# Linear attention with the key sums of both batches first, eight blocks as one sequence, and the halves of the last norms' sums added on GpSimd

### What is the reference?

```python
q, k, v = (src @ Wq + bq), (src @ Wk + bk), (src @ Wv + bv)   # each (b, s, 16, 64)
Q = elu(q) + 1.0
K = elu(k) + 1.0
KV = einsum('bshd,bshm->bhdm', K, v)                # sum over the tokens of a batch
Z = 1.0 / (einsum('bshd,bhd->bsh', Q, K.sum(axis=1)) + EPS)
o = einsum('bshd,bhdm,bsh->bshm', Q, KV, Z).reshape(b, s, H * DH)
x = layer_norm(src + (o @ Wo + bo), g1, be1)
y = gelu(x @ W1 + b1) @ W2 + b2
attn = layer_norm(x + y, g2, be2)                   # tail norm, part 0
x = layernorm(src + attn)                           # tail norm, part 1
```

### Which lines change?

The sums over keys of both batches are made first (`kv` and `ksum` get a batch index), and one pass, `all_blocks`, walks the eight blocks, with the look-ahead and the tail norms carried across the batch boundary. In the tail norms GpSimd adds the two channel halves of `zt` and of `square`, and TensorE does one matmul on each sum instead of two. The places of these matmuls in TensorE's program move: the variance of part 0 from behind the third to behind the fourth hidden chunk of the feed forward; the mean of part 1 from ahead of the second product to behind its third chunk, and its variance from behind the second to behind the sixth. Tiles that only the key sums use are freed before the blocks, and `zt`, `yt` and the two sum tiles are allocated after them.

```diff
@@ class Norm
-    def __init__(self, nc, ctx, name, ones, centred=True):
+    def __init__(self, nc, ctx, name, ones, centred=True, folded=False):
...
+        if folded:
+            self.z_sum_ready, self.square_sum_ready = sem("z_sum_ready"), sem("square_sum_ready")
+        if folded is True:
+            self.sums_in(ctx)
...
+    def sums_in(self, scope):
+        self.z_sum, self.square_sum = (scope.enter_context(self.nc.sbuf_tensor(f"{self.name}_{part}", [P, BLK], F32)) for part in ("z_sum", "square_sum"))
...
+    def pool_sum(self, pool, n, z, z_ready):
+        pool.wait_ge(z_ready, n + 1 + START)
+        pool.wait_ge(self.mean_ready, n + START)
+        self.nc.gpsimd.tensor_tensor(self.z_sum[:], z[:, 0], z[:, 1], ALU.add).then_inc(self.z_sum_ready, 1)
+
+    def pool_square(self, pool, n):
+        pool.wait_ge(self.square_ready, n + 1 + START)
+        pool.wait_ge(self.var_ready, n + START)
+        self.nc.gpsimd.tensor_tensor(self.square_sum[:], self.square[:, 0], self.square[:, 1], ALU.add).then_inc(self.square_sum_ready, 1)
+
+    def tensor_mean_of_sum(self, pe, n, mean_psum):
+        pe.wait_ge(self.z_sum_ready, n + 1 + START)
+        self.nc.tensor.matmul(mean_psum, self.ones[:], self.z_sum[:], start=True, stop=True).then_inc(self.mean_ready, 1)
+
+    def tensor_var_of_sum(self, pe, n, var_psum):
+        pe.wait_ge(self.square_sum_ready, n + 1 + START)
+        self.nc.tensor.matmul(var_psum, self.ones[:], self.square_sum[:], start=True, stop=True).then_inc(self.var_ready, 1)
@@ linear_attention
-        kv, ksum = sb("kv", [P, HP, P]), sb("ksum", [P, HP, 32])
+        kv, ksum = sb("kv", [P, NB, HP, P]), sb("ksum", [P, NB, HP, 32])
...
-        norm, tail = Norm(nc, ctx, "l0_norm", ones), Norm(nc, ctx, "l0_tail", ones)
+        norm, tail = Norm(nc, ctx, "l0_norm", ones), Norm(nc, ctx, "l0_tail", ones, folded="later")
...
-        def block_pass(b):
+        def all_blocks():
...
-                first_n, last_n = NBLK * b, NBLK * b + NBLK - 1
+                first_n, last_n = 0, NB * NBLK - 1
+
+                def batch(n):
+                    return n // NBLK
...
                                 if n > first_n and m == 0:
-                                    tail.tensor_mean(pe, zt, t_ready, 2 * n - 1, mean_ps[:])
-                                if n > first_n and m == 2:
-                                    tail.tensor_var(pe, 2 * n - 2, var_ps[:])
-                            if n > first_n:
-                                tail.tensor_mean(pe, zt, t_ready, 2 * n, mean_ps[:])
+                                    tail.tensor_mean_of_sum(pe, 2 * n - 2, mean_ps[:])
+                                if n > first_n and m == 3:
+                                    tail.tensor_var_of_sum(pe, 2 * n - 2, var_ps[:])
...
                             for f in range(KF):
...
-                                if n > first_n and f == 1:
-                                    tail.tensor_var(pe, 2 * n - 1, var_ps[:])
+                                if n > first_n and f == 2:
+                                    tail.tensor_mean_of_sum(pe, 2 * n - 1, mean_ps[:])
+                                if n > first_n and f == 5:
+                                    tail.tensor_var_of_sum(pe, 2 * n - 1, var_ps[:])
...
                         for part in range(2):
-                            tail.tensor(pe, 2 * last_n + part, zt, t_ready, 2 * last_n + part + 1, mean_ps[:], var_ps[:])
+                            tail.tensor_mean_of_sum(pe, 2 * last_n + part, mean_ps[:])
+                            tail.tensor_var_of_sum(pe, 2 * last_n + part, var_ps[:])
+
+                    @block.gpsimd
+                    def _(pool):
+                        for i in range(2 * last_n + 2):
+                            tail.pool_sum(pool, i, zt, t_ready)
+                            tail.pool_square(pool, i)
...
-                                if n > first_n and m == 2:
+                                if n > first_n and m == 3:
                                     nc.scalar.preload_act_table(ACT.Sqrt)
                                     tail.scalar_std(act, 2 * n - 2, var_ps[:])
...
-        for b in range(NB):
-            kv_pass(b)
-            block_pass(b)
+            for b in range(NB):
+                kv_pass(b, x_tile, k_raw, k_exp, k_elu, v_one, zeros)
+        all_blocks()
```

More of the change, by code:

```diff
@@ L180, in linear_attention @@
         bo, b2, g1, be1, g2, be2 = (cols[:, 16 + 2 * j:18 + 2 * j] for j in range(6))
-        zeros = sb("zeros", [P, BLK])
         gather, pick = sb("head_gather", [P, HP, H]), sb("head_pick", [P, HP, P])
         GROUPS = [slice(32 * c, 32 * c + 32) for c in range(4)]
-        x_tile = sb("x_tile", [P, 2, KD, P])
-        k_raw, k_exp, k_elu = sb("k_raw", [P, FF]), sb("k_exp", [P, FF]), sb("k_elu", [P, FF])
-        v_one = sb("v_one", [P, H, DH + 1])
         HEADS = (slice(0, DH), slice(DH, 2 * DH))
-        kv, ksum = sb("kv", [P, HP, P]), sb("ksum", [P, HP, 32])
+        kv, ksum = sb("kv", [P, NB, HP, P]), sb("ksum", [P, NB, HP, 32])
         SLOTS = 3
@@ L193, in linear_attention @@
         z, y = sb("z", [P, KD, BLK]), sb("y", [P, KD, BLK])
-        zt, yt = sb("l0_zt", [P, KD, BLK]), sb("l0_yt", [P, KD, BLK])
         hidden = o
-        norm, tail = Norm(nc, ctx, "l0_norm", ones), Norm(nc, ctx, "l0_tail", ones)
+        norm, tail = Norm(nc, ctx, "l0_norm", ones), Norm(nc, ctx, "l0_tail", ones, folded="later")
         first_in, x_in, x_padded = sem("l0_first_in"), sem("l0_x_in"), sem("l0_x_padded")
@@ L211, in linear_attention, with kv_pass @@
         NT = T // P
-        def kv_pass(b):
+        def kv_pass(b, x_tile, k_raw, k_exp, k_elu, v_one, zeros):
             with ExitStack() as cp:
@@ L286, in _ @@
                             for r in HEADS:
-                                nc.vector.tensor_copy(kv[r, hp, r], pair(hp)[r, 0:DH]).then_inc(kv_ready, 1)
-                            nc.vector.tensor_scalar(ksum[:, hp, 0:H], gather[:, hp], pair(hp)[:, DH:W], None, ALU.mult).then_inc(kv_ready, 1)
+                                nc.vector.tensor_copy(kv[r, b, hp, r], pair(hp)[r, 0:DH]).then_inc(kv_ready, 1)
+                            nc.vector.tensor_scalar(ksum[:, b, hp, 0:H], gather[:, hp], pair(hp)[:, DH:W], None, ALU.mult).then_inc(kv_ready, 1)
                         dve.wait_ge(kv_ready, 3 * HP * (b + 1) + START)
@@ L336, in _ @@
                         mm.then_inc(kv_summed, 1)
-        def block_pass(b):
+        def all_blocks():
             with ExitStack() as cp:
-                bank = [cp.enter_context(nc.psum_tensor(f"l0_bank{b}_{j}", [P, BLK], F32)) for j in range(8)]
+                bank = [cp.enter_context(nc.psum_tensor(f"l0_bank{j}", [P, BLK], F32)) for j in range(8)]
+                zt, yt = (cp.enter_context(nc.sbuf_tensor(f"l0_{w}", [P, KD, BLK], F32)) for w in ("zt", "yt"))
+                tail.sums_in(cp)
                 num_ps, den_ps, h_ps, acc = bank[2:4], bank[4], bank[0:4], bank[6:8]
@@ L345, in block_pass @@
                 mean_ps, var_ps = bank[4], bank[5]
-                first_n, last_n = NBLK * b, NBLK * b + NBLK - 1
+                first_n, last_n = 0, NB * NBLK - 1
+                def batch(n):
+                    return n // NBLK
                 def tokens(n):
-                    start = PAD + (n - first_n) * BLK
+                    start = PAD + (n % NBLK) * BLK
                     return slice(start, start + BLK)
@@ L356, in query @@
                             for k in range(KD):
-                                mm = nc.tensor.matmul(dst[:], wq[:, k, P * hp:P * hp + P], x[:, k, b, tokens(n)], start=(k == 0), stop=(k == KD - 1))
+                                mm = nc.tensor.matmul(dst[:], wq[:, k, P * hp:P * hp + P], x[:, k, batch(n), tokens(n)], start=(k == 0), stop=(k == KD - 1))
                             mm.then_inc(q_psum_ready, 1)
@@ L369, in numerators @@
                                     for c in range(4):
-                                        mm = nc.tensor.matmul(den_ps[GROUPS[c], :], ksum[:, c if first else 4 + c], q_elu[:, c if first else 4 + c],
+                                        mm = nc.tensor.matmul(den_ps[GROUPS[c], :], ksum[:, batch(n), c if first else 4 + c], q_elu[:, c if first else 4 + c],
                                                               start=first, stop=not first)
@@ L377, in numerators @@
                                     pe.wait_ge(num_copied, HP * n + (g - 1) + START)
-                                nc.tensor.matmul(num_ps[g % 2][:], kv[:, g], q_elu[:, g], start=True, stop=True).then_inc(num_ready, 1)
+                                nc.tensor.matmul(num_ps[g % 2][:], kv[:, batch(n), g], q_elu[:, g], start=True, stop=True).then_inc(num_ready, 1)
                         def first_queries(n):
@@ L531, in last_norms @@
                             dve.wait_ge(ln2_ready, 2 * n + 2 + START)
```

(17 more changed lines are left out.)

### What does the profiler show before the change?

One profiled execution on the slowest core, in us unless ns is written; L12 is line 12 of the kernel. 1 busy time (PEld: TensorE's weight loads), 2 busy tenths in 40 slices (PEclk: granted clock), 3 DMA queues, 4 the chain that ended last, 5 costly groups with the idle time before them and its releaser, 6 DMA issues. The chain is left out here.

```text
span 4442.0 us, 148097 instructions
## 1 busy us (share of the span) xinstructions
PE 3924.3 (88%) x66004; PEld 2652.0 (60%) x66005; DVE 2307.5 (52%) x3463; ACT 1933.2 (44%) x2831; POOL 1450.9 (33%) x1335
## 2 busy tenths in 40 slices
PE   8999798986898864999999999899999999889988
PEld 4433243334345534888788788788787888734433
DVE  4434453443311143766666766666666766624338
ACT  2333223332111113666666666566565666622224
POOL 0000000000400023666666666566565666500001
PEclk9999899996899986999999999999999999989999
DMA  3000000004101122000000000000000000010001
GB/s 124 5 0 0 4 15 0 1 0 179 40 11 37 38 76 78 10 9 11 11 8 11 11 7 11 10 9 11 11 8 11 11 7 11 10 66 28 19 0 38
DMA packets 76179, 105.32 MB, mean 24 GB/s; under 512 B 7408, under 2 KB 58416, under 8 KB 73264
## 3 DMA queue, kind: packets, MB, share of 16 engines
q1 hardware_dynamic: 65328, 73.54, 4.8%
q10 hardware_dynamic: 7168, 14.17, 0.8%
q0 software_dynamic: 3072, 8.39, 0.6%
HBM read 68.16 MB, written 27.92 MB: 22 GB/s over the span
## 5 line engine op out<-in xcount | busy, mean ns | idle before, releaser
L661 POOL MEMSET c_zeros<- 128x256 f32 x1 | 0.3, 311 | 1052.1 <-POOLq L51 1052.1
L1552 DVE TENSOR_TENSOR d_rhs_lv<-d_qk,d_ex 128x256 f32<-128x256 f32 x386 | 262.8, 733 | 0.0
L2145 PE MATMUL f_bank<-f_y,f_w 128*128 128x512 f32 x512 | 225.8, 597 | 15.4 <-DVE f_y L2190 15.4
L1207 POOL TENSOR_TENSOR d_lhs_diag<-d_kb,d_ex 128x512 f32<-128x512 f32 x65 | 147.4, 2268 | 118.8 <-ACT d_exs L1344 114.3
L2145 PEld LDWEIGHTS f_bank<-f_y,f_w 128*128 128x128 f32 x512 | 97.3, 191 | 142.2 <-issue 125.9
L1581 DVE COPY_PREDICATED d_UQ<-d_level_masks,d_Z 128x256 f32<-128x256 uint32 x256 | 99.2, 439 | 151.6 <-issue 115.5
L1224 POOL TENSOR_TENSOR d_MMi<-d_MM,d_masks 128x512 f32<-128x512 f32 x64 | 81.8, 1278 | 244.6 <-ACT d_MM L1348 244.6
L1810 PE MATMUL d_f<-d_wv,d_h 128*64 128x512 f32 x512 | 130.0, 605 | 30.4 <-DVE d_qk L1539 30.2
L1211 POOL TENSOR_TENSOR d_lhs_lv<-d_kb,d_ex 128x256 f32<-128x256 f32 x193 | 151.1, 796 | 0.0
L1241 POOL TENSOR_TENSOR d_kqG<-d_qk,d_exs 128x1024 f32<-128x1024 f32 x64 | 150.8, 2357 | 0.0
L912 DVE TENSOR_TENSOR c_r_hid<-c_r_sl,c_bank 128x512 f32<-128x512 f32 x40 | 27.5, 687 | 234.5 <-PE c_bank L835 127.0
(11 more groups left out here) (373 smaller groups left out, 10536.8 us busy)
## 6 DMA issues: line engine op xcount, KB each, us to landing
sorted_in<-c_zeros SPq DMA_DIRECT2D x1, 5248.0 KB, 27.0
c_r_in<-sorted_in SPq DMA_DIRECT2D x40, 128.0 KB, 2.0
sorted_out<-c_r_y ACTq DMA_DIRECT2D x40, 128.0 KB, 1.7
c_gate<-in_expert_gate SPq DMA_DIRECT2D x9, 512.0 KB, 13.8
c_up<-in_expert_up SPq DMA_DIRECT2D x9, 512.0 KB, 14.6
c_down<-in_expert_down SPq DMA_DIRECT2D x9, 512.0 KB, 14.9
d_xb<-x SPq DMA_DIRECT2D x34, 128.0 KB, 2.7
d_x_res<-x SPq DMA_DIRECT2D x33, 128.0 KB, 2.5
```

What stands on the lines that cost most here:

```text
L1207: nc.gpsimd.tensor_tensor(lhs_diag[:], kb2[p][:, c], ex[:, 4], ALU.mult)
L1552: last = nc.vector.tensor_tensor(rhs_lv[:, l, :, j].rearrange("p h (m t) -> p h m t", t=half), blocks(qk2[p][:, c, :, j], half)[:, :, :, 1 ...
L2145: mm = nc.tensor.matmul(dst[m % 2][:], w[:, k, P * m:P * m + P], y2[:, k], start=(k == 0), stop=(k == KD - 1))
```

### How fast was the old version?

| | before |
|---|---|
| median of 3 runs | 4448.15 us (4445.75 to 4448.66) |
| profiled execution, its own time | 4443.86 us |
| profiled execution, span | 4442.0 us |
| mean granted TensorE clock | 0.96 of full speed |
| TensorE busy | 3924.3 us (88%) |
| VectorE busy | 2307.5 us (52%) |
| ScalarE busy | 1933.2 us (44%) |
| GpSimd busy | 1450.9 us (33%) |

### What was predicted before the run?

The prediction took TensorE to set the time in the linear attention; 44 us from the seam plus 22.6 from the halves less 5 for open adds made 61 us gained, so 4387 us, range 4370 to 4410.

### What happened to the run time?

Change in run time: -1.5%.

The kernel took 4382.22 us (median of 4, 4378.17 to 4390.84) against 4448.4 us: ratio 0.9852, 95% interval 0.984 to 0.9864. Measured a second time it took 4385.39 us against 4444.74 us, ratio 0.9864 (0.9844 to 0.9884). That is 59 to 66 us less.

What follows compares the result with a forecast made beforehand.

Steps and rivals of the forecast that it cites:

- Its two mechanisms: Linear attention: carrying blocks across the batch boundary gains 44 us; halving the tail norms' matmuls gains 22.6 us, less 5.
- TensorE sets the time in the linear attention: Inside blocks TensorE works almost without a gap, so a matmul removed or an idle stretch is worth nearly its length.
- The seam, 44 us: Between the batches, block 3 to block 4: norms carried over, one passage gone, smaller waits; 44 us gained.
- Block 3's two norms: At the batch boundary: 30.4 us hold only their chain; in block 4 they cost 3.8 us, so 26.6 us gained.
- one passage between passes: In the linear attention one of three passages between passes goes, about 6.1 us.
- the wait for y: In block 3 TensorE's wait for y falls from 6.5 us to the 2.25 us of the other blocks.
- the 3.1 us for the denominators: In block 3 this wait goes; with the shorter wait for y, 7 us in all.
- the 4 us put down for smaller waits and half-clock matmuls: At block 3, an estimate of 4 us more gained from smaller waits and half-clock matmuls there.
- The halves, 22.6 us less 5: Twelve tail norms inside blocks each save 1.88 us, 22.6 us; 5 us off for waits at the variance and last drain.
- The adds are covered by the distance between mean and variance: In the blocks, four hidden or output chunks between mean and variance cover most of GpSimd's adds, 1.27 to 2.27 us each.
- The 5 us taken off: Deducted from the gain for waits at the variance and for the last drain, where nothing covers the adds.
- The scenario of a slower kernel: All 32 adds take 2.27 us, each stopping TensorE: 73 us lost against 66 gained, 4455 us; chance of slower 0.02.

Runs made afterwards that it cites:

- the seam change alone: The change without GpSimd's adds, tail norms again two matmuls each in the old places, key sums first and eight blocks in one sequence: 4407.72 us against 4444.74 before.

### Why was the prediction right, and which terms were off?

The prediction was 4387 us, 61 us faster, in a range of 4370 to 4410; 4382 was measured. Its two mechanisms are the causes. By the medians about 37 us come from carrying the eight blocks across the batch boundary, and about 22 us from halving the tail norms' matmuls and moving them to places where GpSimd's add is covered: with the seam change alone the kernel took 37.0 us less than before, and the halves in their new places then took it down by another 22.3 us. The traces of the changed stage show 34.1 and 17.8 us.

**TensorE sets the time in the linear attention.** Right. At full clock (2.4 GHz granted; half clock is 1.2) a block of 78.95 us has TensorE busy for 74.34, and taking out 3.70 us of matmuls takes 3.70 us off the block (82.65 to 78.95). The 4.61 us in which TensorE is idle are the same in both blocks, so at full clock the new places of the matmuls add nothing to the gain of having half as many; full sums in the new places were not run.

**The seam, 44 us.** Block 3's two norms move from a chain with nothing beside it into block 4, one passage between passes goes, and block 3 gets queries to work on ahead. The mechanism was right, and at the seam the size too. The 44 have halved norms in block 4; with full sums there the forecast is about 40 (a norm of two pairs costs 3.76 us, a halved one 1.88, and there are two). With the seam change alone 37.0 was timed and 34.1 traced. From the residual sum z of block 3 to that of block 4 there were 275.6 us before. With the seam change alone it is 84.35 us, and the second pass over keys, now ahead of all blocks, puts off the first z by 144.0 us: 47.2 us less. Block 4 pays 7.1 us for the norms that it carries. That leaves 40.2 us, and 6 us of it are lost again because blocks 0, 5 and 6 run at a lower mean clock than the same blocks before. Inside the 44, the wait for y gave the 4.3 us forecast (26.5 to 22.2 us in all); the 3.1 us for the denominators gave half, because a wait of 1.6 us for the next queries took their place; and the 4 us put down for smaller waits and half-clock matmuls were measured by no run by themselves.

**The halves, 22.6 us less 5.** One of two matmuls goes in each mean and variance. 1.88 us a norm was right: 3.70 us for two. On top of the seam, where the two norms in block 4 are halved as well, the forecast comes to 22.6 + 3.8 - 5, about 21 us; 22.3 were timed and 17.8 traced. But the two parts don't simply add up: in the old order of passes the halves gained only 7.9 us (5.6 traced). With matmuls that nobody reads filling TensorE's waits, the old order's block with two halved norms took 79.13 us instead of 82.20, the same as in the new order. So the work saved is the same, and half-clock stretches hid it.

**The adds are covered by the distance between mean and variance.** Right, and needed. The prediction said that four chunks lie between; it is three (hidden chunks 1 to 3, output chunks 3 to 5). With the matmuls put back to where they stood, TensorE waited 1.34, 0.48 and 0.37 us on the adds in a block, and the kernel was as slow as with no halves at all (4407.67 and 4407.72 us). At the new places no add is waited for in a block. The open adds are those of the last drain, the two norms behind the last block with no other work beside them. From the last `zt` to the end it took 30.3 us before and 33.2 after. Before, and then after, by the timeline:

```profile
1024.29 1.41 DVE L522 SCALAR_TENSOR_TENSOR l_zt<-l_bank,l_columns,y 128x512 f32<-128x512 f32 x2 [5.02 <-PE l_bank L440]
1025.75 1.98 PE L111 MATMUL l_bank<-l_zt,mean_ones 128*128 128x512 f32 x4 [1.56 <-DVE l_zt L522]
...
1053.35 1.22 DVE L152 TENSOR_TENSOR x_first<-l_tail_centre,l_tail_rstd 128x1024 f32<-128x1024 f32 x1
```

```profile
969.45 1.40 DVE L554 SCALAR_TENSOR_TENSOR l_zt<-l_bank,l_columns,y 128x512 f32<-128x512 f32 x2
970.93 1.26 POOL L130 TENSOR_TENSOR l_tail_z_sum<-l_zt 128x512 f32<-128x512 f32 x1 [9.02 <-DVE l_zt L554]
972.25 2.07 PE L139 MATMUL l_bank<-l_tail_z_sum,mean_ones 128*128 128x512 f32 x2 [4.65 <-POOL l_tail_z_sum L130]
...
1001.41 1.23 DVE L177 TENSOR_TENSOR x_first<-l_tail_centre,l_tail_rstd 128x1024 f32<-128x1024 f32 x1
```

Four adds of 1.26 us stand open there, and in the first norm the one matmul at half clock takes 2.07 us where the pair at full clock took 1.98. In the second norm the pairs ran mostly at half clock before, too (3.46 and 3.34 us, now 2.08), so the chain grows by 2.9 us and not by 5. The 5 us taken off were about right: from the last block's z to the end the stage takes 1.0 us longer (86.4 to 87.4), though 3.7 us of matmuls went from it, an estimate of 4.7 us. The scenario of a slower kernel, all 32 adds open at 2.27 us, failed on both counts: 4 are open, at 1.26 us.

**What the sum left out.** It counted half-clock matmuls only as a gain at the seam. In the change's trace blocks 0, 1, 4 and 5 take 11 us more than at full clock; before, the same four lost 3.4 us (1.7 each in blocks 1 and 5). These 8 us, and 2 in block 6, which got only 1.7 us shorter, are what the traced stage lacks: it gained 51.9 us, 9 less than forecast. The timed gain is 59 to 66 us, more than the traced stage. If the stage takes as long in every execution as in the traced one (two traces of the change agree to 0.2 us), the later stages, which no run changed, were 8 to 14 us shorter after the change by the medians. In eight traces they took 3377.6 to 3393.4 us, most of that spread in the delta rule; its source wasn't isolated. So the close agreement of 4387 with 4382 is partly luck: the sum missed 9 us of half clock, and a difference of about that size outside the changed stage made up for it.

### What carries over to other kernels?

Where a pass ends in a chain of small dependent steps, look for other work that can stand behind them: here carrying the sequence across the boundary gave more than trimming the chain. Moving half of a reduction to an idle engine paid here only with the consumer moved later, behind that engine's add; without the move the gain was zero. Price work taken from TensorE at its full clock, and check the granted clock by stretch, for a few microseconds at half clock can hide it.

### What did the hardware show that was not expected?

TensorE waits about 2.24 us for y, the output of the first norm, in each block with look-ahead, then 1.56 and 0.8 us near the denominators. Behind the same waits the granted clock stayed at 2.4 GHz in blocks 2 and 3 of the change and fell to 1.2 GHz for some microseconds in blocks 0, 1, 4 and 5. The 4 us behind the wait for y and behind the 1.56 us in block 1, then behind the 1.56 us in block 4 (stretch, us, busy us and records, granted clock, DMA share, GB/s):

```profile
450.19:454.19 4.00, 4.00 (x6) 0.61 0.00 2
498.19:502.19 4.00, 3.20 (x14) 1.00 0.00 0
736.74:740.74 4.00, 3.19 (x11) 0.63 0.02 4
```

So half clock stands behind either wait, and in block 1 behind the first alone. The first block, with the same instructions, ran at 1.00 before and 0.96 after; in the kernels without filler it took 75.5 us in the old order of passes and 78.6 to 78.7 us in the new one, so what ran ahead of it seems to play a part. Two traces of the change agreed on which blocks. The Trainium skill (TensorE: Matmul & The Clock Gate, Part 1) says that the number of slow matmuls at a kernel's start varies between runs of one kernel; here, in the middle of a kernel, it varied from block to block and repeated between two runs. What decides it is open. With the waits of 2.24 and 1.56 us filled by five matmuls that nobody needs, every stretch between the z of two blocks with both waits filled ran at 1.00, and the stage got 13.9 us shorter with more work in it; no run filled one wait alone throughout. Ahead of the last block only the wait for y is filled; that stretch went from 81.56 us at 0.94 to 78.68 at 0.98, still short of 1.00.
